# Recommendation tower on one core: ten tables by one-hot matmuls, one product matmul per sample

**Profiler page.** One profiled execution on the slowest core, in us unless ns is written; L12 is line 12 of the kernel. 1 busy time (PEld: TensorE's weight loads), 2 busy tenths in 40 slices (PEclk: granted clock), 3 DMA queues, 4 the chain that ended last, 5 costly groups with the idle time before them and its releaser, 6 DMA issues.

```text
span 404.9 us, 8977 instructions
## 1 busy us (share of the span) xinstructions
PE 359.3 (89%) x2932; PEld 347.4 (86%) x2932; DVE 298.3 (74%) x798; ACT 214.5 (53%) x350; POOL 278.3 (69%) x295
## 2 busy tenths in 40 slices
PE   0488756999999998999799998999799979989997
PEld 0477756999999997999799998999799979989986
DVE  4289673996699757996599668995599666993542
ACT  2047481563846365465656376456547374467523
POOL 6777777777777777777777777777777777772000
PEclk9859995999999998999999999999999998999999
DMA  6587686252525354346925494538725363430230
GB/s 158 153 209 200 159 78 186 67 145 76 146 59 135 86 84 126 93 122 71 149 52 147 77 86 123 121 92 80 141 60 150 71 98 107 113 105 26 39 74 0
DMA packets 51549, 43.14 MB, mean 107 GB/s; under 512 B 32775, under 2 KB 45447, under 8 KB 51534
## 3 DMA queue, kind: packets, MB, share of 16 engines
q1 hardware_dynamic: 42318, 24.05, 32.7%
q0 software_dynamic: 9216, 18.89, 17.5%
HBM read 36.94 MB, written 5.98 MB: 106 GB/s over the span
## 4 chain that ended last, share of the span: by engine, by line
PE 33%; DMA 23%; POOL 18%; DVE 10%; issue 10%; SPq 3%; ACT 2%; DVEq 0%; POOLq 0%; ACTq 0%
POOL rows L332 18%; PE ring_g L416 13%; DMA rows<-in_tbl,idx 11%; DMA stage<-in_tbl 5%; PE ring_m L372 5%; DVE onehot L652 5%; PE ring_m L373 5%; DMA rows<-in_tbl,ids_all 4%; PE ring_t L383 3%; DVE zc L743 2%; DVE tab_lo L760 2%; SPq L290 2%; DMA z<-scratch 2%; PE ring_g L423 1%; PE ring_g L424 1%
## 5 line engine op out<-in xcount | busy, mean ns | idle before, releaser
L332 POOL DMA_INDIRECT rows<-in_tbl,idx x252 | 241.6, 959 | 76.8 <-issue 74.7
L652 DVE TENSOR_SCALAR onehot<-idb,rowid 125x256 fp32r<-125x256 int32 x512 | 163.5, 389 | 11.6 <-DMA idb<-in_col_ids 10.3
L372 PE MATMUL ring_m<-onehot,tab_hi 125*128 125x256 f32 x512 | 134.5, 299 | 20.9 <-DVE onehot L652 10.3
L373 PE MATMUL ring_m<-onehot,tab_lo 125*128 125x256 f32 x512 | 129.8, 288 | 0.0
L416 PE MATMUL ring_g<-et 128*123 128x108 f32 x1024 | 122.7, 278 | 3.0 <-issue 1.0
L416 PEld LDWEIGHTS ring_g<-et 128*123 128x123 f32 x1024 | 118.9, 194 | 5.3 <-issue 3.2
L372 PEld LDWEIGHTS ring_m<-onehot,tab_hi 125*128 125x128 f32 x512 | 100.7, 197 | 24.8 <-issue 21.0
L373 PEld LDWEIGHTS ring_m<-onehot,tab_lo 125*128 125x128 f32 x512 | 101.2, 198 | 0.0
L743 DVE COPY zc<-ring_g 27x216 f32<-27x216 f32 x128 | 68.9, 538 | 33.1 <-PE ring_g L416 30.9
L566 ACT COPY zc<-ring_g 27x216 f32<-27x216 f32 x128 | 67.8, 530 | 47.8 <-PE ring_g L416 47.1
L537 ACT COPY et<-ring_t 128x512 f32<-128x512 f32 (+1 forms) x80 | 76.7, 1033 | 12.8 <-PE ring_t L383 12.2
(11 more groups left out here) (82 smaller groups left out, 287.0 us busy)
## 6 DMA issues: line engine op xcount, KB each, us to landing
idb<-in_col_ids SPq DMA_DIRECT2D x8, 896.0 KB, 15.2
scratch<-zc SPq DMA_DIRECT2D x28, 182.2 KB
rows<-in_tbl,idx POOLq DMA_INDIRECT x252, 13.6
stage<-in_tbl SPq DMA_DIRECT2D x8, 448.0 KB
z<-scratch SPq DMA_DIRECT2D x16, 117.0 KB
idb<-in_col_ids SPq DMA_DIRECT2D x8, 128.0 KB, 3.7
dense_x<-in_r_dense_x SPq DMA_DIRECT2D x8, 128.0 KB
z<-scratch SPq DMA_DIRECT2D x8, 104.0 KB
```

The costliest lines, as they stand in the source:

```text
L332: pool.indirect_dma_start(out=rows[:, t, k, :], out_offset=None, in_=tables[f], in_offset=bass.IndirectOffsetOnAxis(ap=indices[:, k:k + 1] ...
L372: nc.tensor.matmul(out, tab_hi[0:ROWS, j, c, :], chosen, start=(c == 0), stop=False)
L373: nc.tensor.matmul(out, tab_lo[0:ROWS, j, c, :], chosen, start=False, stop=(c == CH - 1)).then_inc(onehot_used, 1)
L652: nc.vector.tensor_scalar(onehot[0:ROWS, onehot_slot(j, c), :], idb[0:ROWS, j, :], rowid[0:ROWS, c:c + 1], None, ALU.is_equal).then_inc(on ...
```

**Starting point.**

- measured time: 407.93 us (407.36 to 408.12)
- span of the profiled execution: 404.9 us
- TensorE matmuls busy: 359.3 us (89%), 2932
- TensorE weight loads busy: 347.4 us (86%)
- VectorE busy: 298.3 us (74%)
- ScalarE busy: 214.5 us (53%)
- GpSimd busy: 278.3 us (69%), 295
- mean granted TensorE clock: 0.966 of full speed
- chain that ended last, largest lines: gathers L332 18%, products L416 13%, landing of gathers 11% and 4%

**Task.**

```python
e = jnp.stack([tbl_0[ids[:, 0]], ..., tbl_25[ids[:, 25]]], axis=1)     # 2048 x 26 x 128
combined = jnp.concatenate([e, r_dense_x[:, None, :]], axis=1)         # 27 vectors
z = jnp.einsum('bfd,bgd->bfg', combined, combined)[:, TRIU_I, TRIU_J]  # 351 products
h = jnp.concatenate([z, r_dense_x], axis=1)                            # 479
h = jnp.maximum(h @ W_top1 + b_top1, 0.0)                              # 512
h = jnp.maximum(h @ W_top2 + b_top2, 0.0)                              # 256
y = h @ W_top3                                                         # 1
```

**Patch.**

- Ten tables are held in SBUF instead of eight: nine of 1,000 rows, one of 1,250 (82 chunks of 125 rows instead of 64). 16 tables are gathered, 32 gathers a block instead of 36, 256 in all; GpSimd waits for the transposes itself, and the copy of the indices is gone.
- One comparison makes the one-hot of a whole table (up to 8 chunks, `WIDE` = 4 neighbouring copies of each row number).
- Each sample has a product matmul of its own (27 by 27), written to one of four groups of 32 partitions; 64 samples share a bank, which ScalarE copies out in one instruction. The terms of layers 1 and 2 of the block before stand between them.
- Ids of the first block are spread over the partitions by matmuls, not by a broadcasting DMA. The rests of tables are taken against a copy of the rounded part in PSUM; tables and weights pass through five stages instead of two.
- The bias of layer 1 is a row of its weights; ScalarE rounds layer 1 straight from PSUM. In the tail, stores and loads are shared by two queues, and six extra matmuls stand ahead of the last layer 1.

```diff
-NT = 8
-RESIDENT = [f for f in range(26) if SIZES[f] == ROWS * CH][:NT]
+NT = 10
+RESIDENT = sorted(range(26), key=lambda f: SIZES[f])[:NT]
...
-            def gather(t, indices):
+            def gather(b, t):
                 for k, f in enumerate(GATHERED):
+                    if k % 4 == 0 and b > 0:
+                        pool.wait_ge(rows_transposed, (b - 1) * TL * TU + t * TU + k // 4 + 1)
                     pool.indirect_dma_start(
                         out=rows[:, t, k, :], out_offset=None, in_=tables[f],
-                        in_offset=bass.IndirectOffsetOnAxis(ap=indices[:, k:k + 1], axis=0),
+                        in_offset=bass.IndirectOffsetOnAxis(ap=ids_all[:, b, t, k:k + 1], axis=0),
                     ).then_inc(gathered[t][k // 4], 16)
...
-                    for k in range(8):
-                        four = et[:, t, (8 * u + k) * Q:(8 * u + k + 1) * Q, :]
-                        last = nc.tensor.matmul(ring_g[u % 2][0:GROWS, k, 0:Q * F],
-                                                four.rearrange("d s f -> d (s f)")[:, 0:GROWS],
-                                                four[:, :, 0:F], start=True, stop=True)
+                for k in range(half * GS // 2, (half + 1) * GS // 2):
+                    for q in range(Q):
+                        s = q * G + GS * u + k
+                        one = et[:, t, s // 2, :, s % 2]
+                        last = nc.tensor.matmul(gram[u][32 * q:32 * q + F, k * F:(k + 1) * F],
+                                                one, one[:, 0:F], start=True, stop=True)
...
             def one_block(b):
...
+                behind = not early(b, 1)
+                share = 1 if last_block(b) else (L1_TERMS + L2_TERMS) // (2 * TL * GU)
+                for j in range(1, STEPS):
+                    if j in TURNS:
+                        transpose_rows(b, *TURNS[j])
                     pick_rows(b, j)
+                if behind:
+                    wait_for_layer1(b - 1)
+                for n in range(2 * TL * GU):
+                    if n in (2, 3):
+                        transpose_rows(b, 1, n)
+                    if behind:
+                        mlp_terms(b - 1, share * n, share)
+                    products(b, n // (2 * GU), n // 2 % GU, n % 2)
...
+                    pick_rows(b + 1, 0)
```

More of the change, by code:

```diff
@@ L36 @@
 C = B // NB
-ROWS, CH = 125, 8
-NT = 8
-RESIDENT = [f for f in range(26) if SIZES[f] == ROWS * CH][:NT]
+ROWS = 125
+NT = 10
+RESIDENT = sorted(range(26), key=lambda f: SIZES[f])[:NT]
+CHUNKS = [SIZES[f] // ROWS for f in RESIDENT]
+FIRST = [sum(CHUNKS[:j]) for j in range(NT + 1)]
+KCH = FIRST[NT]
+WIDE = 4
+LEAD = 3
+SLOTS = 3
 GATHERED = [f for f in range(26) if f not in RESIDENT]
@@ L42 @@
 ORDER = RESIDENT + GATHERED + [26]
-FP = 32
+STAGES, UNIT = 5, 8 * D
+TABLE_UNITS = [(j, c, min(8, CHUNKS[j] - c)) for j in range(NT) for c in range(0, CHUNKS[j], 8)]
+UNITS_UPTO = [sum(1 for u in TABLE_UNITS if u[0] <= j) for j in range(NT)]
+NU = len(TABLE_UNITS)
+HALF_BANKS = [(i, h) for i, u in enumerate(TABLE_UNITS) for h in range((u[2] + 3) // 4)]
+LO_UPTO = [sum(1 for i, h in HALF_BANKS if i <= k) for k in range(NU)]
+NL = len(HALF_BANKS)
+W_UNITS = 3
+IDB = 5
 H1, H2 = 512, 256
@@ L48 @@
 ZC = PAIRS // ZROWS
+KROWS = [ZROWS] * (ZC - 1) + [ZROWS + 1, D]
 def pair_rows():
@@ L63, in w1_order, with build @@
     rows = [row(ORDER[r // F], ORDER[r % F]) for r in pair_rows()]
-    return np.array(rows + list(range(PAIRS, PAIRS + D)))
-def build(nc, dense_t, row_ids, col_ids, tables, w1, b1, w2, b2, w3, y):
+    return np.array(rows)
+def build(nc, dense_t, row_ids, col_ids, tables, w1, w2, b2, w3, y):
     fp32, f32r, i32 = mybir.dt.float32, mybir.dt.float32r, mybir.dt.int32
@@ L114, in build @@
         ring_m = [ps(f"ring_m{i}", [P, 512]) for i in range(2)]
[L116 to L120, removed]
+        gram = [ps(f"gram{i}", [P, 512]) for i in range(2)]
+        mlp = ps("mlp", [P, 512])
+        spare = ps("spare", [P, 512])
+        numbers = spare[:, 0:sum(rowid) * WIDE].rearrange("p (n r) -> p n r", r=WIDE)
+        l3_bank = mlp[0:1, :]
         def last_block(b):
@@ L125, in build @@
         L1_UNITS, L2_UNITS = H1 // P, H2 // P
[L127 to L133, removed]
         def l1_out(b, o):
[L137 to L140, removed]
+            banks = [ring_m[1], ring_m[0], *(ring_t if last_block(b) else (ring_m[1], ring_m[0]))]
@@ L142, in l2_out, with h2_of, terms_of @@
+            return banks[o][:, 0:C]
         def l2_out(b, o):
[L143 to L146, removed]
+            if last_block(b):
+                return gram[o][:, 0:C]
+            return mlp[:, o * C:(o + 1) * C]
+        def h2_of(b):
+            return h2_late if isinstance(b, int) and b == NB - 2 else h2
+        def terms_of(b):
+            return (late_hi, late_lo) if isinstance(b, int) and b == NB - 2 else (terms_hi, terms_lo)
@@ new lines, in unit_slots, with unit_used_before @@
+        def unit_slots(i):
+            j, c, n = TABLE_UNITS[i]
+            first = 8 * ((j + (1 if c else 0)) % SLOTS)
+            return onehot[0:ROWS, first:first + n, :]
+        def unit_used_before(b, i):
+            j, c, n = TABLE_UNITS[i]
+            earlier = [k for k in range(i) if unit_slots_first(k) == unit_slots_first(i)]
+            if earlier:
+                return b * NU + earlier[-1] + 1
+            last = [k for k in range(NU) if unit_slots_first(k) == unit_slots_first(i)][-1]
+            return (b - 1) * NU + last + 1
@@ L160, in build @@
-        tiles_begun = sem("tiles_begun")
+        unit_loaded = [sem(f"unit_loaded{i}") for i in range(STAGES)]
         weights_loaded = sem("weights_loaded")
@@ L206, in early, with ids_over_partitions, half_bank, products_in @@
             return isinstance(n, int) and n < depth
[L208 to L219, removed]
-            if early(b, 1):
[L223 to L229, removed]
+        def ids_over_partitions(b, j):
+            if early(b, 1):
+                return spare[:, C:2 * C] if j % 2 else mlp[:, 0:C]
+            return idb[:, j % IDB, :]
+        def half_bank(i, h):
+            j, c, n = TABLE_UNITS[i]
+            first, m = FIRST[j] + c + 4 * h, min(4, n - 4 * h)
+            return slice(first, first + m), slice(4 * h * D, (4 * h + m) * D), gram[h][0:ROWS, 0:m * D]
+        def products_in(t, u):
+            return gram[u][:, 0:GS * F].rearrange("p (s j) -> p j s", j=F)
+        def products_out(t, u):
+            return zc[:, :, t * G + GS * u:t * G + GS * (u + 1)]
+        def on_sp(b, t, q):
+            return not last_block(b) or t == 0 or q < Q // 2
+        def store_products(queue, b, t, q):
+            first, n = (t * G, G) if last_block(b) else (0, TL * G)
+            c = q * TL * G + first
+            queue.dma_start(scratch.rearrange("(i j) c -> i j c", j=F)[:, :, c:c + n],
+                            zc[32 * q:32 * q + F, :, first:first + n]).then_inc(scratch_written, 16)
+        def load_z(queue, k):
+            base = scratch[0:1, :].offset
+            n = min(ZI, F - 1 - ZI * k)
+            src = bass.AP(scratch.tensor, base + (28 * ZI * k + 1) * C, [[28 * C, n], [C, ZD], [1, C]])
+            queue.dma_start(z[0:n * ZD, k, :], src).then_inc(z_loaded[k], 16)
+            if k == ZC - 1:
+                src = bass.AP(scratch.tensor, base + 14 * C, [[28 * C, ZD], [1, C]])
+                queue.dma_start(z[ZROWS - ZD:ZROWS, k, :], src).then_inc(z_loaded[k], 16)
         block = ctx.enter_context(nc.Block())
@@ new lines, in _ @@
+            row = 0
+            for i in (NU, NU + 1):
+                stage_free(i)
+                for k in (2 * (i - NU), 2 * (i - NU) + 1):
+                    n = KROWS[k]
+                    sp.dma_start(stage[0:n, i % STAGES, (k % 2) * H1:(k % 2 + 1) * H1],
+                                 w1[row:row + n]).then_inc(unit_loaded[i % STAGES], 16)
+                    row += n
+            i = NU + 2
+            stage_free(i)
+            for k in range(2):
+                sp.dma_start(stage[:, i % STAGES, k * 2 * H2:(k + 1) * 2 * H2].rearrange("p (k n) -> p k n", n=H2),
+                             w2.rearrange("(k p) n -> p k n", p=P)[:, 2 * k:2 * k + 2, :]).then_inc(unit_loaded[i % STAGES], 16)
@@ L276, in store_y, with write_products @@
                 sp.dma_start(y[bass.ds(b * C, C), :].rearrange("s o -> o s"), ys[:, :]).then_inc(y_stored, 16)
[L278 to L291, removed]
+            def write_products(b, t):
+                sp.wait_ge(products_copied, g_use(b, t, GU - 1) + 1)
+                for q in range(Q):
+                    if on_sp(b, t, q):
+                        store_products(sp, b, t, q)
@@ L298, in exchange, with early_idb @@
[L298 to L306, removed]
+                    if not (last_block(b) and k == ZC - 1):
+                        load_z(sp, k)
+            def early_idb(b):
+                for j in range(IDB):
```

(257 more changed lines are left out.)

471 lines of the change are left out of this document (197 added, 274 removed).

**Forecast.** GpSimd's gathers and TensorE were taken to bound a block; TensorE's 40.5 us with about 2 us of waits gave 42.5, some 13 us less over seven blocks. 407.9 - 13 - 8 gave 387 us, range 368 to 426.

**Outcome.** Change in run time: -8.7%.

The kernel after takes 373.78 us (median of 4 runs, 369.92 to 377.57) beside 407.64 us before: a ratio of 0.9135, 95% interval 0.9088 to 0.9182.

The account below looks back on a forecast made before the run.

Parts of the forecast that it names:

- Two things bound a block, gathers and TensorE: Per block before: gathers repeat every 44.3 us, TensorE's work is 42.2 us; after 32 gathers, TensorE decides.
- 1.23 to 1.25 us a gather, 39.4 us for 32: GpSimd's gathers in a block: 32 instead of 36 take 39.4 us, alone giving back 4.9 us a block.
- The four samples of a step overlap in part, 17 ns a pass, 9 us a block: TensorE's 512 product passes of 27 columns: different partition groups overlap partly, 17 ns each instead of 28, 9 us a block.
- About 2 us of waits: Waits in a block after the change, added to TensorE's 40.5 us to give 42.5 us.
- The first block's gathers end 10 us earlier (eight fewer), of which I count 8: Start of the kernel: the first block's gathers end 10 us earlier with eight fewer; 8 us counted as gain.
- The tail as it is: End of the kernel: the tail was left as it is, with no gain counted in the forecast.

**Why the prediction was right, and where its sizes were off.**

The forecast was 387 us (368 to 426), 5% faster; measured were 373.8 us, 8.7% faster (ratio 0.9135). The main cause of the gain is that the two engines that limit a block were relieved together: 32 gathers instead of 36 bring GpSimd from 45.0 to 40.0 us a block, and product matmuls of one sample, issued to the four 32-partition groups in turn, hold TensorE to 40.1 us although it picks two tables more. A block went from 45.5 to 40.1 us. Neither half does it alone: four gathers a block fewer in the kernel before gave 391.8 us (blocks of 43.4 us, with GpSimd now waiting for indices that TensorE's transposes release), the rest of the change with 36 gathers 400.0 us (blocks of 44.1 us). Together they gave 34 us, more than 16 and 9.

Point by point:

- "Two things bound a block, gathers and TensorE": right. In the kernel after, taking away four more gathers a block moved nothing clear (370.6 us, blocks of 40.0 us), halving the products left blocks at 39.9 us with the gathers back as 47% of the chain of waits, and both together gave blocks of 37.2 us and 337.8 us in all.
- "1.23 to 1.25 us a gather, 39.4 us for 32": right; the step stayed 1.25 us, 40.0 us for 32. The block before was read from one pair of neighbours as 44.3 us, while five blocks of its loop average 45.5 us, so the gain was counted from too low a start.
- "The four samples of a step overlap in part, 17 ns a pass, 9 us a block": the mechanism was right and this term mis-sized. The passes take 12.5 ns on average, 6.4 us a block. With the order turned so that neighbours share a group they take 25.5 ns, a block 46.5 us and the kernel 410.4 us: without the overlap there is no gain. The Trainium skill ("TensorE: Matmul & The Clock Gate", "Wait — 56ns, not 53.3ns?") says that starts of small matmuls never come closer than about 25 ns. The trace agrees for neighbours of one group (25.5 ns) and not for neighbours of different groups (12.5 ns). For those the Trainium skill ("TensorE: Matmul & The Clock Gate", "Part 3: Packing small matmuls — row/col tiling") says that tiles overlap, which the trace bears out.
- "About 2 us of waits": there were none to speak of; TensorE is busy for 39.8 of 40 us in the loop. With passes at 12.5 ns the sum of the forecast is 37.9 us of instructions without waits, and 40.1 were measured: the switches between large and small matmuls (a start some 0.2 us after the one before, where 0.12 us is usual) were not in the sum. With eight stretches of passes and eight groups of transposes a block they come to some 2 us, by an estimate from these starts.
- "The first block's gathers end 10 us earlier (eight fewer), of which I count 8": the count was wrong. A block has four gathers fewer, not eight, and the last gather of block 0 is issued 6.8 us earlier (41.5 beside 48.3 us). The last product of block 0 ends at 69.4 us in the profiled execution after and at 74.1 us before, 4.7 us earlier. But that execution is late there: its first product starts at 51.1 us, where it starts at 46.4 us with only the order of the products turned and at 45.8 us with half of them, though the same gather is issued at 41.7 and 41.6 us. From that start block 0 would end some 9 us earlier than before (an estimate: 46.4 and 18.3 us of products, against 74.1). That 8 came near this is luck: four gathers fewer in the kernel before moved that end by 3.5 us only (to 70.6 us), and in the kernel after the products of block 0 take long themselves. Their 512 passes need 18.3 us, with gaps of 1 to 4 us, where the same number takes 6.4 us in the loop. The gaps go with packets of the DMA queue "instruction"; the loop is loaded in its first turn, with no gap over 0.4 us between its larger matmuls, and later turns load none. With half of the products the kernel took 356.4 us; against the run with 28 gathers a block, 8.7 us of that gain arose in block 0 and not in the pace.
- "The tail as it is": right; from the last product to the end it is 22.7 us before, 24.4 us in the profiled execution after, and 22.7 to 22.9 us in the five other kernels with the new tail, so the reordered tail shows no gain.

By the ends of each block's last products the two spans differ by 4.7 us at the start, 26.1 us over seven blocks (44.0 to 40.3 us each on average) and -1.7 us at the end, 29.1 us in all; the forecast had 8, 13 and 0. So the forecast fell short in the blocks, and there by half. The last of the seven, outside the loop, grew from 36.0 to 39.3 us, with gaps that again go with loaded code. The median gained some 5 us more than these two spans show. The late start and the longer tail of the profiled execution are of that size; what held it up there is not settled. The first products of block 0, in the profiled execution after and with only the order of the products turned:

```profile
51.10 1.76 PE L456 MATMUL gram<-et 128*27 128x27 f32 x128 [0.79 <-issue]
```

```profile
46.38 3.12 PE L456 MATMUL gram<-et 128*27 128x27 f32 x128 [0.79 <-issue]
```

**What to carry to other kernels.**

When two engines are within a few per cent of each other over a block, price both before and after, since a cut on one is worth only the distance to the other, and test it by cutting each alone and both. Many small matmuls can be cheaper than few padded ones, but their order decides: send neighbours to different groups of 32 output partitions. Price blocks that stand outside the loop by themselves: the same 512 passes took 6.4 us between large matmuls in the loop and 18.3 us in a stretch of their own, whose code is loaded while it runs.

**What the runs showed of the hardware.**

- A load of 27 weight columns and an fp32 pass over 27 columns start every 12.5 ns on average when four groups of 32 output partitions take turns, and every 25.5 ns when eight neighbours share a group.
- In block 0 the small passes come in stretches of about 128, with gaps of 0.7 to 4.3 us between stretches in which the profile names no releaser. 128 passes with their weight loads are 256 instructions. The Trainium skill ("Runtime: NRT & Kernel Launch", "Instruction fetch mechanics") says that instructions are refilled in blocks of 256 and that fetching is hidden behind their issue. The spacing of the gaps agrees with the first: in the kernel after with 28 gathers a block each of the four gaps ends 2.3 to 2.6 us after the start of a packet of 16,384 bytes on the DMA queue "instruction". If fetching is their cause, it is not hidden here, where 256 instructions took about 2 us. In the loop, where nine larger matmuls follow every 64 passes, TensorE waits for at most 0.5 us at a time (110 to 290 us of the kernel after). That holds in the first turn too, in which five such packets come in the run with 28 gathers (longest wait there 0.4 us). No run tested this.
- The granted clock fell in that stretch: in the profiled execution after it fell to half (1.2 of 2.4 GHz) at 64.1 us, in a gap of 2.0 us that followed one of 3.3 us and one of 0.6 us, and rose at 74.3 us, 5 us into the picks, which until then started every 0.21 us instead of 0.12 us.
